# Batch 1's routed work in two units of one chunk each, with new orders on four engines

## The chip, the cores and the metric

The kernel runs on one core of one Trainium2 chip. The metric is the device time of one launch in microseconds (us). TensorE is called PE here, VectorE DVE, ScalarE ACT, GpSimd POOL and SyncE SP; each works through its own list of instructions in order and waits on semaphores.

## The reference

One transformer block on x of shape (2, 1024, 128), all in float32: causal attention with one head of 128, a residual and a layer norm, then a mixture of experts and a second residual and layer norm.

```
scores = softmax(xt @ gate_w.T)
idx    = top_k(scores + gate_bias, 2)
weights = scores at idx
for e in range(8):
    gate_e = sum(where(idx == e, weights, 0))
    y += gate_e * ((silu(xt @ w1[e].T) * (xt @ w3[e].T)) @ w2[e].T)
z = (silu(xt @ sw1.T) * (xt @ sw3.T)) @ sw2.T      # two shared experts
out = layernorm(x1 + y + z)
```

Each of the 2048 tokens goes to two of eight experts; all go through the two shared ones.

## The kernel before, in words

**Pieces.** The 2048 tokens are 16 tiles of 128 rows (g = 0 to 15), 4 chunks of 512 (f = 0 to 3) and 2 batches of 1024. Batch 0 is chunks 0 and 1, batch 1 is chunks 2 and 3.

**Attention** (g = 0 to 15). PE makes the scores of tile g + 1, DVE takes the row maximum (`row_max`, L527), ACT the exponential (`exp`, L406), PE transposes the probabilities (L893), ACT or DVE copies them out (`pT_out`), PE multiplies with V (`attend`, L915). DVE then adds the residual (`norm1_sum`, L560) and takes mean and variance. POOL raises the variance to the power -0.5 (`rstd1_tile`, L301), and DVE applies the norm (L577), which gives x1.

**Router**, once for each chunk when its four x1 tiles are there. PE transposes x1 (L923), ACT copies it out, PE multiplies with the gate (`logits`, L929), DVE subtracts the maximum (`router_centre`), ACT takes the exponential (`router_exp`, L428), DVE finds the two best experts (`router_top`, L594 to L612), PE counts for each token how many before it chose the same expert (`ranks`, L937 to L946), and DVE turns this into a row number (`router_slots`, L617 to L626). POOL then scatters the x1 rows to a region for each expert in DRAM (`scatter`, L325; eight indirect DMAs for each chunk).

**Routed work**, once for each batch. Rows of one expert are taken 128 at a time, as a tile. With up to 2048 rows a batch, 8 first tiles (one for each expert) and at most 15 more tiles are made, 23 in all. The number of more tiles is fixed when the program is built; which expert each serves stands in a table that DVE makes from the counts (`tile_table`, L635 to L650). Four tiles are a group: 2 groups of first tiles and 4 of more tiles (the last of three). For the groups of more tiles DVE copies the chosen experts' weights together (`pick_w`, L689 to L693). For each group SP loads the rows (L251, L261), PE transposes them (L958), multiplies up (`up`, L988), ACT takes silu, DVE multiplies (`h_step`, L677), PE multiplies down (`down`, L1011), ACT copies out and stores to DRAM (`y_store`, L456).

**Order.** The list `STEPS` sets the order of the feed-forward work: the two shared experts on chunk 0, the six groups of batch 0, the shared ones on chunk 1, the six groups of batch 1, the shared ones on chunks 2 and 3. PE, ACT and DVE all follow it; DVE's other work is put between its `h_step(j)` by hand, and so is POOL's.

**Return.** When all results of a batch are stored and the row numbers are there (`y_rows`), POOL gathers them (`gather`, L336; eight indirect DMAs for each chunk). DVE adds them, weighted, to the shared result (`routed_sum`, L709), takes mean and variance (`norm2_stats`), POOL the power (`rstd2_tiles`, L307), DVE applies the norm (`norm2_apply`, L727) and SP stores the output in six parts (L266).

Of the kernel before, what the change touches and what calls it, by code (L numbers as in the profile page):

```python
# [5 lines left out]
def attention_moe_block(nc, x, xT_in, w_att, cols_in, rows_in, w1T_in, w3T_in, w2T_in, out):  # L6
# [25 lines left out]
    MORE = (TOPK * S - 1) // P  # L32
    TILES = E + MORE
    FG = E // CT
    MG = -(-MORE // CT)
    RG = FG + MG
# [18 lines left out]
    def group_of(g, k):  # L55
# [13 lines left out]
    Z_USES = ([("s", 0)] + [("r", n) for n in range(RG)] + [("s", 1)] + [("r", n) for n in range(RG, B * RG)]  # L69
              + [("s", 2), ("s", 3)])  # L70
# [4 lines left out]

    def tiles_of(n):
        return CT if n % RG < FG else min(CT, MORE - CT * (n % RG - FG))

    def more_no(n):

        b, k = divmod(n, RG)
        return MG * b + k - FG if k >= FG else None

    def group_no(m):
        return RG * (m // MG) + FG + m % MG

# [5 lines left out]
    ys_dram = [nc.dram_tensor(f"ys_scratch{b}", (TILES * P, D), f32, kind="Internal").ap() for b in range(B)]  # L92

    with ExitStack() as ctx:
# [12 lines left out]
        region_no = sb("region_no", [P, E], i32)  # L107
        row_base = sb("row_base", [P, E], i32)
        skip_base = sb("skip_base", [P, E], i32)
        upto = sb("upto", [P, E, E])  # L110
        tile_no = sb("tile_no", [P, MORE], i32)
# [48 lines left out]
        count = sb("count", [P, B, E], i32)  # L160
# [3 lines left out]
        past = sb("past", [P, MORE, E])  # L164
        past_n = sb("past_n", [P, MORE, E])
        tile_e = sb("tile_e", [P, MORE])
        tile_0 = sb("tile_0", [P, MORE])
        tile_in = sb("tile_in", [P, MORE])
        table = sb("table", [P, B, 2, MORE], i32)
        skip = sb("skip", [P, B, E])  # L170
# [14 lines left out]
        act_dummy = sb("act_dummy", [P, 4])  # L185
        y2 = y1
# [25 lines left out]
        scattered = [sem(f"scattered{b}") for b in range(B)]  # L212
# [9 lines left out]
        var2_ready, rstd2_ready, o_ready, stored = sem("var2_ready"), sem("rstd2_ready"), sem("o_ready"), sem("stored")  # L222

# [3 lines left out]
        def _(sp):  # L227
# [17 lines left out]
            def load_x(n):  # L245
                if n >= RING:
                    sp.wait_ge(xsT_made, n - RING + 1)
                rows_in = xs_dram[n // RG]
                if more_no(n) is None:
                    e0 = CT * (n % RG)  # L250
                    sp.dma_start(x_in[:, n % RING, :, :],  # L251
                                 rows_in[0:E * S, :].rearrange("(e s) d -> e s d", s=S)[e0:e0 + CT, 0:P, :]
                                 .rearrange("e p d -> p e d")).then_inc(x_loaded[n % RING], 16)
                    return
                b, k = divmod(more_no(n), MG)
                _, first_rows = nc.values_load_multi_w_load_instructions(
                    table[0:1, b, 0, CT * k:CT * k + tiles_of(n)], engines=[mybir.EngineType.SP], min_val=0,
# [5 lines left out]
            def store(k):  # L263
                sp.wait_ge(o_ready, k + 1)
# [4 lines left out]
            for b in range(B):  # L269
                sp.wait_ge(scattered[b], 16 * NT // B * TOPK)  # L270
                for k in range(RG):
                    if k == FG:
                        sp.wait_ge(table_ready, b + 1)
                    load_x(RG * b + k)
            for k in range(len(PARTS)):
                store(k)
# [3 lines left out]
        def _(pool):  # L280
# [39 lines left out]
            def scatter(f, t):  # L320
# [3 lines left out]
                for k in range(TOPK):  # L324
                    nc.gpsimd.indirect_dma_start(  # L325
                        xs_dram[f // 2], bass.IndirectOffsetOnAxis(slots[:, f, k, t:t + 1], 0),
                        x1[:, CT * f + t, :], None).then_inc(scattered[f // 2], 16)

            def gather(f, t):
                if t == 0:  # L330
                    b = f // 2
                    pool.wait_ge(rows_y_ready, f + 1)
                    for k in range(YRING):
                        pool.wait_ge(y_stored[k], 16 * len(range(k, RG * (b + 1), YRING)))
                for k in range(TOPK):
                    nc.gpsimd.indirect_dma_start(  # L336
                        y_back[:, f, t, k, :], None, ys_dram[f // 2],
# [9 lines left out]
            nc.gpsimd.iota(region_no[:, :], pattern=[[S, E]], base=0, channel_multiplier=0)  # L347
            nc.gpsimd.iota(row_base[:, :], pattern=[[P - S, E]], base=0, channel_multiplier=0)
            nc.gpsimd.iota(skip_base[:, :], pattern=[[-P, E]], base=(E - 1) * P, channel_multiplier=0)
            nc.gpsimd.iota(tile_no[:, :], pattern=[[1, MORE]], base=0, channel_multiplier=0)  # L350
# [3 lines left out]
            for g in range(1, NT):  # L354
# [10 lines left out]
            for t in range(1, CT):  # L365
                scatter(2, t)
            for t in range(CT):
                scatter(3, t)
            for f in (0, 1):
# [3 lines left out]
            for t in range(CT):  # L373
                gather(2, t)
# [7 lines left out]
        def _(act):  # L382
# [69 lines left out]
            def y_store(n):  # L452
                b, k = divmod(n, RG)
                w = tiles_of(n)
                act.wait_ge(z_free, Z["r", n] + 1)
                act.dma_start(ys_dram[b][CT * P * k:CT * P * k + P * w, :].rearrange("(t p) d -> p t d", p=P),  # L456
                              y_out[:, n % YRING, 0:w, :]).then_inc(y_stored[n % YRING], 16)

# [7 lines left out]
            for g in range(NT):  # L466
                if g == 7:
                    kq_later(1, 2)
                if g == 10:
                    x1T_out(1)  # L470
# [16 lines left out]
                if g == 9:  # L487
                    v_later(1, 1)
                if g == 15:
# [6 lines left out]
                if g == 11:  # L496
# [626 lines left out]
```

## Time and profile before

| | us |
|---|---|
| median of 3 runs (lowest, highest) | 169.25 (168.62, 170.38) |
| the profiled execution | 168.43 |
| its span, first to last instruction | 166.7 |
| mean granted TensorE clock | 0.923 |

The profiled execution's time is its span and 1.73 us around it. It lies 0.82 us under the median of the three runs. Starts in the rows are us from the span's start.

### The profile page before, as it was taken

How to read it: one execution, taken by the hardware profiler on the slowest of the kernel's cores; microseconds unless marked ns; L12 is line 12 of the kernel's file. 1: busy time of each engine (PE TensorE's matmuls, PEld its weight loads, DVE VectorE, ACT ScalarE, POOL GpSimd, SP SyncE). 2: the span in 40 equal slices, each digit the busy share in tenths (PEclk: the TensorE clock that was granted, in tenths of full speed). 3: DMA queues.
4: the chain of work that ended last, by engine and by line, in shares of the span. 5: the costliest groups of instructions: out<-in, count | busy, mean ns of one | idle time of the engine just before them, and what ended most of it. 6: DMA issues, size and time to landing. Idle time of an engine off the chain costs nothing.

```text
span 166.7 us, 2769 instructions
## 1 busy us (share of the span) xinstructions
PE 124.7 (75%) x843; PEld 97.8 (59%) x843; DVE 105.9 (64%) x420; ACT 60.6 (36%) x122; POOL 82.5 (49%) x109
## 2 busy tenths in 40 slices
PE   6799998987699699795399999879999996000000
PEld 2367676866568369654399998479998464000000
DVE  4058773639877967956807877765735996296560
ACT  3255447341353346624613554514564411000000
POOL 3005241041168487888714770067777277877620
PEclk9999999999999999999969999999999999855555
DMA  4899999980001111115443345735547413241130
GB/s 123 265 338 293 418 421 427 421 371 12 0 22 47 33 31 53 47 40 165 125 115 95 110 141 152 213 112 149 158 126 172 127 37 86 73 110 47 45 104 8
DMA packets 22719, 24.32 MB, mean 146 GB/s; under 512 B 2224, under 2 KB 19760, under 8 KB 21680
## 3 DMA queue, kind: packets, MB, share of 16 engines
q1 hardware_dynamic: 14144, 16.65, 29.3%
q0 software_dynamic: 2048, 4.20, 9.0%
q10 hardware_dynamic: 6512, 3.29, 6.8%
q8 instruction: 7, 0.11, 0.3%
q14 instruction: 8, 0.07, 0.2%
HBM read 9.45 MB, written 14.68 MB: 145 GB/s over the span
## 4 chain that ended last, share of the span: by engine, by line
PE 44%; POOL 18%; DVE 14%; issue 11%; DMA 4%; ACT 3%; DVEq 2%; POOLq 0%; ACTq 0%
PE ps_s L988 11%; POOL y_back L336 9%; POOL xs_scratch L325 6%; PE ps_s L878 6%; PE ps_z L915 5%; PE ps_z L1011 5%; DMA watt<-in_w_att_dram 3%; PE ps_m L849 3%; PE ps_z L1007 3%; PE ps_t L958 2%; PE ps_m L853 2%; PE ps_m L929 2%; PE ps_t L893 2%; POOL rstd L307 2%; DVEq L689 2%
## 5 line engine op out<-in xcount | busy, mean ns | idle before, releaser
L336 POOL DMA_INDIRECT y_back<-ys_scratch,rows_y x32 | 30.7, 961 | 19.5 <-DMA ys_scratch<-y_out 10.4
L325 POOL DMA_INDIRECT xs_scratch<-x,slots x32 | 31.8, 995 | 14.3 <-issue 8.4
L301 POOL TENSOR_TENSOR rstd<-ve,minus_half 128x1 f32<-128x1 f32 x16 | 9.3, 580 | 36.9 <-DVE ve L573 36.8
L915 PE MATMUL ps_z<-v,pT 128*128 128x128 f32 x144 | 19.2, 279 | 2.3 <-ACT pT L415 1.5
L915 PEld LDWEIGHTS ps_z<-v,pT 128*128 128x128 f32 x144 | 17.6, 192 | 5.2 <-ACT pT L415 3.2
L406 ACT ACTIVATE probs<-ps_s,negmax 128x128 f32<-128x128 f32 (+7 forms) x16 | 11.9, 742 | 23.9 <-DVE negmax L527 23.9
L677 DVE TENSOR_TENSOR h<-silu,ps_s 128x512 f32<-128x512 f32 (+1 forms) x20 | 13.3, 671 | 8.8 <-PE ps_s L988 4.6
L878 PE MATMUL ps_s<-kT,qT 128*128 128x512 f32 (+3 forms) x48 | 18.4, 494 | 0.0
L527 DVE TENSOR_REDUCE negmax<-ps_s 128x1 f32<-128x128 f32 (+7 forms) x16 | 12.1, 755 | 8.4 <-PE ps_s L880 8.3
L442 ACT ACTIVATE silu<-ps_s 128x512 f32<-128x512 f32 (+1 forms) x20 | 11.8, 588 | 12.8 <-PE ps_s L981 9.8
L981 PE MATMUL ps_s<-x1T,ws 128*128 128x512 f32 x32 | 15.0, 596 | 0.3 <-DVE h L677 0.3
L988 PE MATMUL ps_s<-xsT,w_in 128*128 128x128 f32 x120 | 14.8, 276 | 0.2 <-DVE w_in L693 0.2
L988 PEld LDWEIGHTS ps_s<-xsT,w_in 128*128 128x128 f32 x120 | 14.0, 192 | 0.4 <-issue 0.4
L693 DVE COPY w_in<-we 128x384 f32 x30 | 9.3, 372 | 3.0 <-issue 2.4
L435 ACT COPY xsT<-ps_t 128x512 f32<-128x512 f32 (+1 forms) x12 | 6.7, 567 | 12.1 <-PE ps_t L958 9.1
L560 DVE SCALAR_TENSOR_TENSOR xs<-ps_z,rinv,xs 128x128 f32<-128x128 f32 x16 | 5.5, 346 | 8.7 <-PE ps_z L915 8.6
L988 PE MATMUL ps_s<-xsT,we 128*128 128x128 f32 x64 | 8.9, 300 | 2.5 <-issue 2.5
L449 ACT COPY y_out<-ps_z 128x512 f32<-128x512 f32 (+1 forms) x12 | 6.8, 568 | 11.0 <-PE ps_z L1011 11.0
L878 PEld LDWEIGHTS ps_s<-kT,qT 128*128 128x128 f32 x48 | 7.9, 190 | 4.6 <-issue 4.3
L1007 PEld LDWEIGHTS ps_z<-ws,h 128*128 128x128 f32 x64 | 8.2, 206 | 4.0 <-DVE h L677 3.5
L415 ACT COPY pT<-ps_t 128x512 f32<-128x512 f32 (+3 forms) x20 | 9.0, 476 | 4.2 <-PE ps_t L893 4.2
L893 PE MATMUL ps_t<-ident,probs 128*128 128x128 f32 x72 | 10.5, 273 | 0.0
(131 smaller groups left out, 217.6 us busy)
## 6 DMA issues: line engine op xcount, KB each, us to landing
xs_scratch<-y_back SPq DMA_DIRECT2D x2, 4160.0 KB, 20.1
ys_scratch<-y_out ACTq DMA_DIRECT2D x10, 256.0 KB, 2.2
x_in<-xs_scratch SPq DMA_DIRECT2D x30, 64.0 KB, 1.8
x_in<-xs_scratch SPq DMA_DIRECT2D x4, 256.0 KB, 3.5
out_dram<-xs SPq DMA_DIRECT2D x3, 256.0 KB, 2.4
xT<-in_xT_dram SPq DMA_DIRECT2D x2, 256.0 KB, 4.8
xT<-in_xT_dram SPq DMA_DIRECT2D x1, 512.0 KB, 9.1
we<-in_w1T_dram SPq DMA_DIRECT2D x1, 512.0 KB, 6.4
```

The lines of the kernel that those rows point to most:

```text
L325: nc.gpsimd.indirect_dma_start(xs_dram[f // 2], bass.IndirectOffsetOnAxis(slots[:, f, k, t:t + 1], 0), x1[:, CT * f + t, :], None).then_in ...
L336: nc.gpsimd.indirect_dma_start(y_back[:, f, t, k, :], None, ys_dram[f // 2], bass.IndirectOffsetOnAxis(rows_y[:, f, k, t:t + 1], 0)).then_ ...
L406: nc.scalar.activation(probs[:, g % 2, 0:w], ps_s[:, g % 2, 0:w], ACT.Exp, bias=negmax[:, g:g + 1], accum_out=rowsum[:, g:g + 1]).then_inc ...
L442: nc.scalar.activation(silu[:, j % 2, 0:w], ps_s[:, j % 2, 0:w], ACT.Silu).then_inc(silu_ready, 1)
L527: nc.vector.tensor_reduce(negmax[:, g:g + 1], ps_s[:, g % 2, 0:(g % ST + 1) * P], AX.X, ALU.max, negate=True).then_inc(negmax_ready, 1)
L677: nc.vector.tensor_tensor(h[:, j % 4, 0:w], silu[:, j % 2, 0:w], ps_s[:, j % 2, C:C + w], ALU.mult).then_inc(h_ready, 1)
L878: mm(ps_s[:, g % 2, k0:k1], qT[:, b, P * i:P * (i + 1)], kT[:, b, k0:k1], start=True, stop=k1 != (i + 1) * P)
L893: last = nc.tensor.transpose(ps_t[:, n % 2, P * (j - j0):P * (j - j0 + 1)], probs[:, g % 2, P * j:P * (j + 1)], ident[:, :])
L915: last = mm(ps_z[:, P * t:P * (t + 1)], pT[:, g % 2, P * j:P * (j + 1)], v[:, ST * b + j, :], start=j == 0, stop=j == i)
L981: mm(ps_s[:, j % 2, C * w:C * (w + 1)], ws[w][:, P * s:P * (s + 1)], x1T[:, n], start=True, stop=True).then_inc(made, 1)
L988: last = mm(ps_s[:, j % 2, C * w + P * t:C * w + P * (t + 1)], weights(n, t)[:, P * w:P * (w + 1)], xsT[:, n % 2, P * t:P * (t + 1)], star ...
L1007: last = mm(ps_z[:, P * t:P * (t + 1)], h[:, (j - 1 + k) % 4, P * t:P * (t + 1)], ws[2][:, P * k:P * (k + 1)], start=k == 0, stop=k == SH - 1)
```

## The change

Batch 1's routed work becomes two units, chunk 2 and chunk 3, so that there are three units: batch 0, chunk 2, chunk 3. Each has its own tables, tiles, results in DRAM and semaphore on which SP waits for the scatters. A unit of one chunk has up to 1024 rows, so 8 first tiles and at most 7 more: 15 tiles, 4 groups. In all there are 23 + 15 + 15 = 53 tiles in 14 groups; before, there were 46 in 12. The two chunks share batch 1's regions; chunk 3's rows start 512 rows into each.

Orders change as follows. The routed groups of chunk 2 follow those of batch 0 at once, and the shared experts on chunk 1 come after them. Chunk 1's router runs one tile of attention earlier. Batch 0's table is made inside attention (at g = 14). The gate weights are taken in a step of their own (`router_gates`). Chunk 0's shared down product goes ahead of the first routed up. ACT no longer loads a table between chunk 3's exponential and the first xsT copies. At the end ACT applies chunk 2's norm in two passes (`centred`, `scaled`) in DVE's place.

```diff
-    MORE = (TOPK * S - 1) // P
+    UNITS = [(0, 1), (2,), (3,)]
+    MORE = [(TOPK * C * len(chunks) - 1) // P for chunks in UNITS]
...
-    STEPS = ([("s", 0, s) for s in range(SH)] + [("r", n, 0) for n in range(RG)]
-             + [("s", 1, s) for s in range(SH)] + [("r", n, 0) for n in range(RG, B * RG)]
+    STEPS = ([("s", 0, s) for s in range(SH)] + [("r", n, 0) for n in range(RG0[2])]
+             + [("s", 1, s) for s in range(SH)] + [("r", n, 0) for n in range(RG0[2], NR)]
              + [("s", f, s) for f in (2, 3) for s in range(SH)])
...
-            for b in range(B):
-                sp.wait_ge(scattered[b], 16 * NT // B * TOPK)
-                for k in range(RG):
+            for u in range(NU):
+                sp.wait_ge(scattered[u], 16 * CT * len(UNITS[u]) * TOPK)
+                for k in range(RG[u]):
...
-                if g in (NT - 4, NT - 3):
-                    scatter(1, 2 * (g - NT + 4))
-                    scatter(1, 2 * (g - NT + 4) + 1)
-                if g == NT - 2:
-                    scatter(2, 0)
...
+                if g == NT - 5:
+                    scatter(1, 0)
+                if g == NT - 4:
+                    scatter(1, 1)
+                    scatter(1, 2)
+                if g == NT - 3:
+                    scatter(1, 3)
...
-            for f in (0, 1):
+            for f in (0, 1, 2):
                 for t in range(CT):
                     gather(f, t)
             rstd2_tiles(0)
-            for t in range(CT):
-                gather(2, t)
             rstd2_tiles(1)
...
+            def centred(k):
+                t0, t1 = PARTS[k]
+                act.wait_ge(mean2_ready, 1)
+                for g in range(t0, t1):
+                    last = nc.scalar.activation(y2[:, g, :], y2[:, g, :], ACT.Identity, bias=less_mean[:, g - t0:g - t0 + 1])
+                last.then_inc(centred_ready, 1)
...
-                    nc.scalar.activation(act_dummy[:, 3:4], warm[:, 0:1], ACT.Silu)
...
+                if g == 14:
+                    tile_table(0)
...
+                    if g == 15:
+                        router_gates(2)
...
-                if kind == "r" and n == RG:
-                    transpose_x_in(RG)
-                    down(j - 1)
-                if kind == "r" and 0 < n and n + 1 < B * RG and n + 1 != RG:
+                    down(1)
+                if kind == "r" and 0 < n and n + 1 < NR:
                     transpose_x_in(n + 1)
                 up(j)
-                if j > 1 and not (kind == "r" and n == RG):
+                if j > 2:
                     down(j - 1)
```

The first place is the end of POOL's list: rows on xs_scratch are scatters, rows on y_back gathers, rstd 128x4 is the power of four tiles of the second norm. Before:

```order
L301 TENSOR_TENSOR rstd<-ve,minus_half 128x1
L325 DMA xs_scratch<-x,slots 8320x128 x2
L301 TENSOR_TENSOR rstd<-ve,minus_half 128x1
L325 DMA xs_scratch<-x,slots 8320x128 x14
L336 DMA y_back<-ys_scratch,rows_y 128x128 x16
L307 TENSOR_TENSOR rstd<-ve,minus_half 128x4
L336 DMA y_back<-ys_scratch,rows_y 128x128 x8
L307 TENSOR_TENSOR rstd<-ve,minus_half 128x4
L336 DMA y_back<-ys_scratch,rows_y 128x128 x8
```

Changed:

```order
L345 DMA xs_scratch<-x,slots 8320x128 x2
L321 TENSOR_TENSOR rstd<-ve,minus_half 128x1 x2
L345 DMA xs_scratch<-x,slots 8320x128 x16
L356 DMA y_back<-ys_scratch,rows_y 128x128 x24
L327 TENSOR_TENSOR rstd<-ve,minus_half 128x4 x2
L356 DMA y_back<-ys_scratch,rows_y 128x128 x8
```

The powers of tiles 14 and 15 stand ahead of all of chunk 2's scatters, chunk 2's gathers follow those of batch 0 with nothing between, and two powers stand ahead of chunk 3's gathers.

The second place is DVE's list from chunk 3's logits to the first routed `h_step` (h, the last row but one before, the last row in the changed list); lmax and cent are `router_centre`, TENSOR_LOAD and COPY w_in are `pick_w`. Before:

```order
L677 TENSOR_TENSOR h<-silu,ps_s 128x512
L583 TENSOR_REDUCE lmax<-ps_m 128x4
L584 TENSOR_TENSOR cent<-ps_m,lmax 128x32
L594 TENSOR_REDUCE esum<-expo 128x4
...
L612 TENSOR_REDUCE gates<-picked 128x8
L699 TENSOR_TENSOR xs<-ps_z,x 128x512
L617 TENSOR_TENSOR slot_no<-ps_m,region_no 128x32
...
L677 TENSOR_TENSOR h<-silu,ps_s 128x512
L689 TENSOR_LOAD table
```

Changed:

```order
L716 TENSOR_TENSOR h<-silu,ps_s 128x512
L619 TENSOR_REDUCE lmax<-ps_m 128x4
L620 TENSOR_TENSOR cent<-ps_m,lmax 128x32
L729 TENSOR_LOAD table
...
L733 COPY w_in<-we 128x384
L630 TENSOR_REDUCE esum<-expo 128x4
...
L650 TENSOR_REDUCE gates<-picked 128x8
L655 TENSOR_TENSOR slot_no<-ps_m,region_no 128x32
...
L716 TENSOR_TENSOR h<-silu,ps_s 128x512
```

The first weights are picked ahead of chunk 3's choice of experts, and the shared sum (L699), which waits for PE, no longer stands ahead of chunk 3's row numbers.

The third place is PE's list after the last group of batch 0's first products; ps_s<-xsT is an up product, ps_z<-w_in,h or we,h a down product, ps_s<-x1T,ws the shared experts. Before:

```order
L988 MATMUL ps_s<-xsT,w_in 128x128 x6
L1011 MATMUL ps_z<-w_in,h 128x128 x4
L981 MATMUL ps_s<-x1T,ws 128x512 x2
L1011 MATMUL ps_z<-w_in,h 128x128 x3
L981 MATMUL ps_s<-x1T,ws 128x512 x2
```

Changed:

```order
L1013 MATMUL ps_t<-ident,x_in 128x128 x4
L1043 MATMUL ps_s<-xsT,w_in 128x128 x6
L1066 MATMUL ps_z<-w_in,h 128x128 x4
L1013 MATMUL ps_t<-ident,x_in 128x128 x4
L1043 MATMUL ps_s<-xsT,we 128x128 x8
L1066 MATMUL ps_z<-w_in,h 128x128 x3
```

Ahead of batch 0's last down product (x3) stand two transposes of chunk 2's groups and one routed up product, in place of one shared up product.

## Rows read from the trace of the kernel before

**Rows 1.** The page: granted clock in tenths, 40 slices of 4.17 us.

```profile
PEclk9999999999999999999969999999999999855555
```

**Rows 2.** The chain of waits in order of time: start, length, what.

```profile
79.85 2.54 issue
82.39 3.10 PE ps_s L988 x16
...
161.18 0.34 DVE xs L727
```

**Rows 3.** POOL's timeline: start, length, instruction, idle before and its end.

```profile
89.52 0.96 POOL L325 DMA_INDIRECT xs_scratch<-x,slots  x1 [5.72 <-DVE slots L626]
...
98.46 1.02 POOL L325 DMA_INDIRECT xs_scratch<-x,slots  x1 [0.30 <-issue]
109.09 1.00 POOL L336 DMA_INDIRECT y_back<-ys_scratch,rows_y  x1 [9.62 <-DMA ys_scratch<-y_out]
...
127.98 0.95 POOL L336 DMA_INDIRECT y_back<-ys_scratch,rows_y  x1 [0.30 <-issue]
132.11 1.05 POOL L307 TENSOR_TENSOR rstd<-ve,minus_half 128x4 f32<-128x4 f32 x1 [3.18 <-DVE ve L721]
133.98 1.01 POOL L336 DMA_INDIRECT y_back<-ys_scratch,rows_y  x1 [0.82 <-DMA ys_scratch<-y_out]
...
145.15 1.07 POOL L336 DMA_INDIRECT y_back<-ys_scratch,rows_y  x1 [0.19 <-issue]
...
154.04 0.94 POOL L336 DMA_INDIRECT y_back<-ys_scratch,rows_y  x1 [0.30 <-issue]
```

**Rows 4.** PE's timeline, as Rows 3.

```profile
46.88 0.66 PE L923 MATMUL ps_m<-ident,x 128*128 128x128 f32 x4 [0.30 <-DVE x L577]
...
69.91 2.02 PE L915 MATMUL ps_z<-v,pT 128*128 128x128 f32 x16 [0.65 <-DVE xs L560]
...
76.53 0.66 PE L923 MATMUL ps_m<-ident,x 128*128 128x128 f32 x4 [1.16 <-DVE x L577]
...
92.05 2.02 PE L988 MATMUL ps_s<-xsT,w_in 128*128 128x128 f32 x16 [0.23 <-DVE w_in L693]
...
95.24 1.95 PE L988 MATMUL ps_s<-xsT,w_in 128*128 128x128 f32 x16
...
105.55 1.88 PE L981 MATMUL ps_s<-x1T,ws 128*128 128x512 f32 x4
...
109.44 2.05 PE L1007 MATMUL ps_z<-ws,h 128*128 128x128 f32 x16 [1.57 <-DVE h L677]
```

**Rows 5.** DVE's timeline, as Rows 3.

```profile
62.40 1.22 DVE L527 TENSOR_REDUCE negmax<-ps_s 128x1 f32<-128x1024 f32 x1 [1.09 <-PE ps_s L880]
...
66.46 0.19 DVE L594 TENSOR_REDUCE esum<-expo 128x4 f32<-128x32 f32 x1 [0.23 <-ACT expo L428]
...
76.39 0.17 DVE L635 TENSOR_SCALAR n_tiles<-count 128x8 int32<-128x8 int32 x1
...
79.03 0.68 DVE L677 TENSOR_TENSOR h<-silu,ps_s 128x512 f32<-128x512 f32 x1
...
80.33 0.19 DVE L594 TENSOR_REDUCE esum<-expo 128x4 f32<-128x32 f32 x1 [0.30 <-ACT expo L428]
...
82.63 0.19 DVE L610 TENSOR_TENSOR any<-chosen 128x32 bf16<-128x32 f32 x1
...
90.56 1.35 DVE L693 COPY w_in<-we 128x384 f32 x4 [0.65 <-issue]
...
159.01 0.73 DVE L709 SCALAR_TENSOR_TENSOR xs<-y_back,gates,xs 128x128 f32<-128x128 f32 x2
```

**Rows 6.** ACT's timeline, as Rows 3.

```profile
64.76 0.96 ACT L415 COPY pT<-ps_t 128x512 f32<-128x512 f32 x2
...
81.72 1.05 ACT L435 COPY xsT<-ps_t 128x512 f32<-128x512 f32 x2
```

**Rows 7.** The gathers' own view (L336): time from issue to landing.

```profile
DMA to landing us min/median/max: 2.4/2.5/3.2
```

More of the change, by code:

```diff
@@ L26, in attention_moe_block @@
     assert D == P and S == 2 * C and B == 2 and SH == 2
-    MORE = (TOPK * S - 1) // P
-    TILES = E + MORE
+    UNITS = [(0, 1), (2,), (3,)]
+    NU = len(UNITS)
+    UNIT_OF = [u for u, chunks in enumerate(UNITS) for _ in chunks]
+    MORE = [(TOPK * C * len(chunks) - 1) // P for chunks in UNITS]
     FG = E // CT
-    MG = -(-MORE // CT)
-    RG = FG + MG
+    MG = [-(-more // CT) for more in MORE]
+    RG = [FG + m for m in MG]
+    RG0 = [sum(RG[:u]) for u in range(NU + 1)]
+    MG0 = [sum(MG[:u]) for u in range(NU + 1)]
+    NR = RG0[NU]
+    ROW0 = [0, 0, C]
     RING = 7
@@ L91, in attention_moe_block @@
     xs_dram = [nc.dram_tensor(f"xs_scratch{b}", (REGION, D), f32, kind="Internal").ap() for b in range(B)]
-    ys_dram = [nc.dram_tensor(f"ys_scratch{b}", (TILES * P, D), f32, kind="Internal").ap() for b in range(B)]
+    ys_dram = [nc.dram_tensor(f"ys_scratch{u}", ((E + MORE[u]) * P, D), f32, kind="Internal").ap() for u in range(NU)]
     with ExitStack() as ctx:
@@ L500, in _ @@
                 kind, n, s = STEPS[j]
-                if kind == "r" and n + 1 < B * RG and n + 1 != RG:
+                if kind == "r" and n + 1 < NR:
                     xsT_out(n + 1)
+                if kind == "r" and n == 0:
+                    nc.scalar.activation(act_dummy[:, 3:4], warm[:, 0:1], ACT.Silu)
                 silu_step(j)
@@ new lines, in tile_table @@
+                nc.vector.tensor_reduce(tile_e[:, 0:more], past[:, 0:more, :], AX.X, ALU.add)
+                link(nc.vector.tensor_tensor(past_n[:, 0:more, :], past[:, 0:more, :],
+                                             n_tiles[:, :].unsqueeze(1).to_broadcast([P, more, E]), ALU.mult))
+                link(nc.vector.tensor_reduce(tile_0[:, 0:more], past_n[:, 0:more, :], AX.X, ALU.add))
+                nc.vector.tensor_scalar(table[:, u, 1, 0:more], tile_e[:, 0:more], float(E - 1), None, ALU.min)
@@ L939, in ranks @@
                     last = mm(ps_m[:, E * k:E * CT], ones16[:, :], now[:, 0:E * (CT - k)], start=False,
-                              stop=k == CT - 1 and f % 2 == 0)
-                if f % 2:
+                              stop=k == CT - 1 and f != 1)
+                if f == 1:
                     for t in range(CT):
                         mm(ps_m[:, 0:CT * E], ones16[:, :],
-                           any16[:, f - 1, t:t + 1, :].to_broadcast([P, CT, E]), start=False, stop=t == CT - 1)
-                    for t in range(2 * CT):
-                        last = mm(ps_m[:, CT * E:CT * E + E], ones16[:, :], any16[:, f - 1 + t // CT, t % CT, :],
-                                  start=t == 0, stop=t == 2 * CT - 1)
+                           any16[:, 0, t:t + 1, :].to_broadcast([P, CT, E]), start=False, stop=t == CT - 1)
+                if f:
+                    tiles = [(c, t) for c in UNITS[UNIT_OF[f]] for t in range(CT)]
+                    for k, (c, t) in enumerate(tiles):
+                        last = mm(ps_m[:, CT * E:CT * E + E], ones16[:, :], any16[:, c, t, :],
+                                  start=k == 0, stop=k == len(tiles) - 1)
                 last.then_inc(m_made, 1)
```

241 lines of the change are left out of this document (133 added, 108 removed).

## The prediction

> **What bounds the kernel now.** I read the page's slices first: the granted clock of TensorE, at 10 tenths or just under it for most of the span, is at 5 for the last five slices [rows 1], so PE has gone quiet some 20 us before the end and another engine carries it. The chain of waits ends with the last norm at 161.18, done at 161.52 [rows 2]; the span runs 5.18 us beyond that, to 166.7, for the last store and the closing waits. POOL's timeline tells the rest [rows 3]. Its gathers run in three trains. Batch 0's 16 start at 109.09, after a 9.62 us wait for the results to be stored, and the last is issued at 127.98: 18.89 us for 15 steps, 1.26 us each. Then POOL stands, with one power of 1.05 us in it, until batch 1's results are stored: chunk 2's gathers start at 133.98, chunk 3's at 145.15, and the last one is issued at 154.04. Of the 5.05 us from 128.93 to 133.98 only that power is work. The end is therefore set by when the first gather can start, by how many steps of 1.26 us stand in the queue, and by that hole.
>
> Upstream, PE stands for 2.54 us from 79.85 and its next 16 products take 3.10 us [rows 2], where the same kind at 95.24 takes 1.95 [rows 4]: the granted clock falls in that slice [rows 1]. The wait is for ACT's xsT copies at 81.72 [rows 6], behind two function-table loads and chunk 3's exponential, and that exponential stands behind DVE's table (76.39 to 79.03, 2.64 us [rows 5]).
>
> **Part by part, along the path to the first gather.**
>
> *Attention.* PE's transposes of chunk 1's x1 now stand ahead of the scores of tile 11. They cannot start before 46.88 [rows 4], so those scores and what follows slip; I carry 1.2 us of it to the scores of tile 15, since later waits on the router take up some. Batch 0's table (2.64 us) now stands ahead of tile 15's row maximum. Before, DVE idled 1.09 us there, at 62.40 [rows 5], so 1.55 shows. Together the row maximum is 2.7 us late (65.1). ACT's exponential of tile 15 and then its copies of tile 14 (0.96, before at 64.76 [rows 6]) follow, and chunk 2's exponential stands behind them: I get the start of that router's choice at 68.75 against 66.46 [rows 5], +2.3. The gate weights (about 0.5) now stand behind the residual that the last `attend` waits for, so `attend` of tile 15 starts at 69.91 [rows 4] + 1.85 = 71.75.
>
> *Start of the routed work.* From that attend to chunk 3's transposes it was 6.62 us, of which 1.16 waited for x1 [rows 4], because tile 15's power stood behind ten scatters of chunks 1 and 2. In the new list it does not; without the wait the transposes start at 77.2 (+0.7). From there to the end of PE's logits and first row transposes was 3.32 (76.53 to 79.85): 80.5. Then come the shared down product, 2.05 (as at 109.44 [rows 4]), the first routed up, 1.95, both without a stop and at full clock: 84.5, where ACT's copies are ready because no table load precedes them. DVE is then the later one: logits at about 79.6, `pick_w(0)` 2.4 (load and four copies, as round 90.56 [rows 5]), the choice 2.5 (from 80.33 to the end of `any` at 82.82 [rows 5]): 84.9. Ranks, four transposes, the second up and the first routed down add 4 us; the third up, that of the first picked group, starts at **88.9 against 92.05** [rows 4], 3.2 earlier. Chunk 3's row numbers come at about 86 and not at 89.5 [rows 3].
>
> *To the first gather.* Before, 17.04 us lay between 92.05 and 109.09 [rows 3, 4]. Ahead of batch 0's last result there is now one routed up (1.95) and two sets of four transposes (0.66 each, as at 76.53) in place of one shared up (1.88) [rows 4]: 1.4, and some 1.1 where they overlap. First gather: 88.9 + 17.04 + 1.1 = **107.0**.
>
> *The gathers.* 24 in one train: the last starts 23 x 1.26 later, at 136.0, and is issued at 136.9. Two powers (1.05 each [rows 3], 0.2 for the next issue): chunk 3's start at **139.2 against 145.15**. The last is issued 8.89 us later [rows 3], at 148.1.
>
> *Is the data there?* Chunk 2's results: four groups behind batch 0's, stored near 118, asked for at 127. Chunk 3's: 53 tiles in place of 46 cost PE 7 more tiles, about 0.78 us each from a group of 3.19 (92.05 to 95.24 [rows 4]), 5.5 us. Adding the up, down and shared products from 88.9 on gives the last routed down at 131 and its store landed at 134.4: 4.8 us ahead of 139.2. So the seven tiles are paid in PE's slack. Scatters of chunk 3 end near 96.5, PE wants those rows near 109.
>
> *The end.* The last gather lands 2.5 us after its start [rows 7], 150.6. From the same place before (159.01 [rows 5]) to the last norm's end (161.52) was 2.51: 153.1. DVE alone has about 13.3 us of work after its last `h_step` (near 140.2): two norms, chunk 2's sum and statistics, the last shared sum and chunk 3's parts, each as long as before and without their waits. That ends at 153.5, so the two are level. Add 5.18, and 0.4 for chunk 2's store, which now stands just ahead of the last one on SP: 159.0. ACT's two passes over chunk 2 take four norms off DVE. No row shows them; eight passes of 128 columns lie between two copies of 512 (1.05 [rows 6]) and eight of DVE's norms (0.34 each [rows 2], 2.7), and after chunk 2's power near 150 the second half ends by 151.5 either way. The four more constant tables that POOL makes at the start lie in its wait for the first variances and cost nothing.
>
> **Sum.** 166.7 - 7.7 = 159.0 of span, with the 1.73 around it 160.7. That is against the profiled execution's 168.43, which lies 0.8 under the median of 169.25; leaning a little to the median I say **161.0**.
>
> **A rule weighed.** In the trace, chunk 3's eight scatters run from 89.52 to 99.48, seven steps of 1.28 [rows 3], while DVE makes its copies of weights, 1.35 for four, from 90.56 on [rows 5]; the gathers with few copies beside them take 1.26. So copies and descriptor work go side by side here, at 0.02 a step. The Trainium skill, page "SBUF — State Buffer", section "A bandwidth-pool intuition that's wrong (but worth ruling out)", says otherwise: a float32 copy between two SBUF places holds the port that POOL needs to write its descriptors, and an indirect DMA of about 0.62 us then took 3.1. By that figure the 15 copies and norms that I put under the new gathers would cost some 37 us, an estimate, and the span would be 196 in place of 159.0; the trace does not agree.
>
> **Rivals.**
> 1. *The routed stream comes late.* DVE's list between the first two routed groups and batch 0's row numbers is nearly full by my count, 16 us of work in 15, and an exposed table load of 0.65 at each pick [rows 5] would make DVE the bound. For: DVE's idle before `h_step` is small there. Against: PE ran through 92 to 107 without a hole. If each of five picks adds 0.65, first gather and end are 3.3 late: 164. If PE falls more than 4.8 behind, chunk 3's store becomes the bound, with the same price per us. Chance 0.20.
> 2. *POOL starved by DVE's copies*, as a mechanism of this kernel: each of the seven last copies (0.35) and eight norms (0.3) under the gathers holds up the train for its own length, 4.9 us: 165.9. Chance 0.05; the rows above speak against it. The lock that the Trainium skill describes on that page would work in this way.
> 3. *Slower: the clock does not hold in attention.* Before, a PE wait of 2.54 was followed by a low granted clock [rows 1, 2] and one of 1.57 at 109.44 was not [rows 1, 4]. I count four new or longer waits from 45 us on (1.2, 1.3, 1.55, 0.9). Each that lowers the clock costs what that one cost, 1.15 on its first 16 products [rows 2, 4], and up to as much on the next 16, 2.3. All four together are 9.2 and give 169.9, already slower than before; if the clock stayed low from 46 to 77, PE's some 25 us of products there would double, and the time come near 180. I take 171. It decides whether waits of 1.2 to 1.55 already lower the clock; 1.57 did not. Chance 0.04.
>
> **Numbers.** My forecast, 157.5 to 163.5, has 0.68, and 0.03 is for less than that. Of rival 1's 0.20, where more than two thirds of DVE's work would have to be exposed to get there, 0.03 ends within 1% and 0.01 beyond; of rival 2's 0.05, 0.01 within. About 1% (1.7 us) is what a measurement of this kernel can tell from no change. The low end, 157, is attention costing nothing and the store hidden; the high end, **166.0**, takes in rivals 1 and 2. Faster 0.91, same 0.04, slower 0.05.
>
> **What would show it.** Right: one train of 24 gathers at 1.26 from about 107 with no wait inside, chunk 3's at about 139 with no wait for ys_scratch; no PE wait above 2 us between 76 and 90 and a clock of 1.00 there; the first picked up near 89. Wrong: a POOL gather that waits for y_out in the middle of the train (rival 1), steps well above 1.26 beside copies (rival 2), a granted clock below 1 before 77 (rival 3), or DVE's final sums starting later than their gathers land by more than 1 us.

## The result, and the profile after

| | before, us | after, us |
|---|---|---|
| median of 4 runs each (lowest, highest) | 169.22 (168.62, 170.38) | 164.57 (162.50, 165.02) |
| the profiled execution: time, span | 168.43, 166.7 | 162.50, 160.8 |
| mean granted clock in it | 0.923 | 0.950 |

The ratio after to before is 0.969 (95% interval 0.960 to 0.978); a second set gave 163.03 against 169.10, 0.966 (0.959 to 0.973). The median is 3.6 above the forecast's 161.0: above its 157.5 to 163.5 and inside the outer bounds, 157 and 166.0. The profiled execution is the fastest of its set: the forecast's 159.0 of span stands against 160.8 in it.

The page's granted clock, 40 slices of 4.02 us, to be read against [rows 1]:

```profile
PEclk9999999999999999969999999999999999999555
```

The low slice at 83 us is gone, three low slices are left at the end for five, and a new low slice stands at 68 to 72 us.

POOL's timeline of the changed kernel (start, length, instruction, idle before and what ended it), against [rows 3]:

```profile
109.41 1.00 POOL L356 DMA_INDIRECT y_back<-ys_scratch,rows_y  x1 [12.04 <-DMA ys_scratch<-y_out]
...
138.28 0.94 POOL L356 DMA_INDIRECT y_back<-ys_scratch,rows_y  x1 [0.30 <-issue]
139.25 2.04 POOL L327 TENSOR_TENSOR rstd<-ve,minus_half 128x4 f32<-128x4 f32 x2
141.47 1.01 POOL L356 DMA_INDIRECT y_back<-ys_scratch,rows_y  x1 [0.18 <-issue]
...
150.46 0.94 POOL L356 DMA_INDIRECT y_back<-ys_scratch,rows_y  x1 [0.30 <-issue]
151.42 2.28 POOL L327 TENSOR_TENSOR rstd<-ve,minus_half 128x4 f32<-128x4 f32 x3
154.50 0.72 POOL L327 TENSOR_TENSOR rstd<-ve,minus_half 128x1 f32<-128x1 f32 x1 [0.80 <-DVE ve L761]
```

24 gathers run in one train, 23 steps of 1.255 us, with no wait for results in it: the hole is closed. But the train starts no earlier than before (109.09), and chunk 3's gathers at 141.47, not 139.2.

PE's timeline, the same columns, against [rows 4]:

```profile
46.75 0.66 PE L976 MATMUL ps_m<-ident,x 128*128 128x128 f32 x4 [1.22 <-DVE x L613]
...
68.26 2.24 PE L968 MATMUL ps_z<-v,pT 128*128 128x128 f32 x14 [1.76 <-ACT pT L435]
70.29 1.91 PE L946 MATMUL ps_t<-ident,probs 128*128 128x128 f32 x8
...
72.88 2.06 PE L968 MATMUL ps_z<-v,pT 128*128 128x128 f32 x16 [0.48 <-ACT pT L435]
...
78.21 0.60 PE L976 MATMUL ps_m<-ident,x 128*128 128x128 f32 x4
...
81.31 1.95 PE L1062 MATMUL ps_z<-ws,h 128*128 128x128 f32 x16
83.09 1.95 PE L1043 MATMUL ps_s<-xsT,we 128*128 128x128 f32 x16
85.86 0.19 PE L990 MATMUL ps_m<-any,before 128*128 128x32 bf16 x1 [0.82 <-DVE any L646]
...
89.85 1.95 PE L1043 MATMUL ps_s<-xsT,w_in 128*128 128x128 f32 x16
```

From 78 to 90 us PE stands for no more than 0.82 us, and the first routed up takes 1.95 in place of 3.10 [rows 2]. The first picked group starts at 89.85: 2.2 earlier than in [rows 4], with 3.2 forecast. Just before the first gather, the queues of SP and ACT:

```profile
104.01 0.94 SPq L267 DMA_DIRECT2D x_in<-xs_scratch  x2
104.93 0.37 ACTq L476 DMA_DIRECT2D ys_scratch<-y_out  x1
```

and in the kernel before:

```profile
102.09 1.01 SPq L251 DMA_DIRECT2D x_in<-xs_scratch  x2
106.26 0.37 ACTq L456 DMA_DIRECT2D ys_scratch<-y_out  x1
```

Batch 0's last store is issued at 104.93 and the first gather starts 4.48 us later; before, it was 2.83 (106.26 to 109.09). Two row loads of 256 KB, chunk 3's, go out right ahead of it; before, two such loads went out 4.17 us ahead of it.

### The profile page after: what moved, and what is told of

Same layout as the page of the kernel before. It is cut to its first block, busy times and chain, and to the rows that moved or that the text cites. A ratio compares the mean times of both kernels' runs of the same rounds, so it can differ in the third digit from the quotient of the medians.

```text
span 160.8 us, 2908 instructions
## 1 busy us (share of the span) xinstructions
PE 128.9 (80%) x888; PEld 102.9 (64%) x888; DVE 108.5 (67%) x433; ACT 66.1 (41%) x136; POOL 82.5 (51%) x113
## 3 DMA queue, kind: packets, MB, share of 16 engines
q10 hardware_dynamic: 7440, 3.75, 8.2%
## 4 chain that ended last, share of the span: by engine, by line
PE 49%; POOL 17%; DVE 14%; issue 8%; DMA 4%; ACT 3%; DVEq 1%; POOLq 1%
POOL y_back L356 14%; PE ps_s L1043 9%; PE ps_z L968 9%; PE ps_s L931 6%; PE ps_z L1066 5%; PE ps_s L1036 3%; PE ps_m L902 3%; PE ps_t L946 3%; DMA watt<-in_w_att_dram 3%; POOL rstd L327 3%; PE ps_t L1013 2%; PE ps_m L906 2%; PE ps_m L982 2%; DVE negmax L563 1%; DVE xs L596 1%
## 5 line engine op out<-in xcount | busy, mean ns | idle before, releaser
L968 PE MATMUL ps_z<-v,pT 128*128 128x128 f32 x144 | 19.8, 284 | 3.6 <-ACT pT L435 3.6
L716 DVE TENSOR_TENSOR h<-silu,ps_s 128x512 f32<-128x512 f32 (+1 forms) x22 | 14.6, 666 | 8.6 <-ACT silu L462 3.9
L462 ACT ACTIVATE silu<-ps_s 128x512 f32<-128x512 f32 (+1 forms) x22 | 12.9, 585 | 11.8 <-PE ps_s L1036 9.9
L1043 PE MATMUL ps_s<-xsT,w_in 128*128 128x128 f32 x116 | 14.3, 275 | 0.0
L469 ACT COPY y_out<-ps_z 128x512 f32<-128x512 f32 (+1 forms) x14 | 7.9, 563 | 12.4 <-PE ps_z L1066 12.4
L1043 PE MATMUL ps_s<-xsT,we 128*128 128x128 f32 x96 | 11.7, 275 | 0.0
L455 ACT COPY xsT<-ps_t 128x512 f32<-128x512 f32 (+1 forms) x14 | 7.8, 562 | 9.5 <-PE ps_t L1013 5.1
L946 PE MATMUL ps_t<-ident,probs 128*128 128x128 f32 x72 | 11.4, 289 | 0.0
L1043 PEld LDWEIGHTS ps_s<-xsT,we 128*128 128x128 f32 x96 | 11.2, 192 | 0.0
```

What stands on the lines that cost most here:

```text
L462: nc.scalar.activation(silu[:, j % 2, 0:w], ps_s[:, j % 2, 0:w], ACT.Silu).then_inc(silu_ready, 1)
L716: nc.vector.tensor_tensor(h[:, j % 4, 0:w], silu[:, j % 2, 0:w], ps_s[:, j % 2, C:C + w], ALU.mult).then_inc(h_ready, 1)
L946: last = nc.tensor.transpose(ps_t[:, n % 2, P * (j - j0):P * (j - j0 + 1)], probs[:, g % 2, P * j:P * (j + 1)], ident[:, :])
L968: last = mm(ps_z[:, P * t:P * (t + 1)], pT[:, g % 2, P * j:P * (j + 1)], v[:, ST * b + j, :], start=j == 0, stop=j == i)
L1043: last = mm(ps_s[:, j % 2, C * w + P * t:C * w + P * (t + 1)], weights(n, t)[:, P * w:P * (w + 1)], xsT[:, n % 2, P * t:P * (t + 1)], star ...
```

## The experiments

All ten are timed in five rounds beside the kernel before. An early mark, PE's transposes of chunk 1's x1, stands at 46.1 to 46.9 us in some of their profiles and at 48.6 to 48.9 in others, so between profiles I compare intervals, not starts.

**The changed kernel again.**

> The changed kernel once more, as the common yardstick of this set. Every theory expects the time that it had: 164.6 us median against 169.2 for the kernel before, ratio 0.97. The profile should again show the first gather near 109.4, one train of 24 at 1.26 us, and one slice below full clock between 60 and 80 us.

163.03 us, ratio 0.966 (0.959 to 0.973). Its PE rows, and the windows of 4 us (busy time by engine, then PEclk) of this profile:

```profile
68.24 1.83 PE L968 MATMUL ps_z<-v,pT 128*128 128x128 f32 x14 [1.76 <-ACT pT L435]
...
71.66 2.05 PE L968 MATMUL ps_z<-v,pT 128*128 128x128 f32 x16 [0.42 <-ACT pT L435]
...
68.00:72.00 4.00, 3.35 (x33) 3.07 (x34) 3.31 (x24) 1.76 (x5) 3.48 (x4) 1.00 0.15 49
```

and the same window in the first profile of the changed kernel:

```profile
68.00:72.00 4.00, 3.74 (x23) 3.68 (x24) 3.29 (x24) 0.92 (x3) 3.47 (x4) 0.69 0.14 49
```

The same program, the same wait of 1.76 us ending at the same time, and the clock falls in one execution and holds in the other. Without the fall the last products of attention start at 71.66 and the first picked group at 88.63 (forecast 71.75 and 88.9). The low slice that I expected is not there. The Trainium skill, page "TensorE: Matmul & The Clock Gate", section "What's actually happening", says that the chip's watch over PE's activity runs freely and does not start with the kernel; two outcomes after one wait agree with that, though no run here shows the watch itself.

**Chunk 3's row loads later.**

```diff
                 for k in range(RG[u]):
...
+                    if u == 2 and k == 0:
+                        sp.wait_ge(y_stored[(RG0[1] - 1) % YRING], 16 * len(range((RG0[1] - 1) % YRING, RG0[1], YRING)))
                     load_x(RG0[u] + k)
```

> SP's two 256 KB row loads of chunk 3 wait until batch 0's last results are stored; nothing else is changed. Theory A (these loads, issued at 104.0 and 104.5, share the DMA engines with the store issued at 104.93 and make it land 4.5 us later in place of 2.8): the store lands by 107.9, the first gather starts near 107.9 in place of 109.4, and the whole comes out 1.5 us shorter, 163.0. PE wants chunk 3's rows at 110.3 and gets them near 110.8, which costs nothing. Rival B (the store is held up by the seven small loads before them, or by the engines' state in general): first gather stays at 109.4, time 164.6.

161.07 us, ratio 0.949 (0.942 to 0.956). SP's, ACT's and POOL's rows:

```profile
105.91 0.37 ACTq L478 DMA_DIRECT2D ys_scratch<-y_out  x1
108.02 0.94 SPq L267 DMA_DIRECT2D x_in<-xs_scratch  x2
108.84 1.06 POOL L358 DMA_INDIRECT y_back<-ys_scratch,rows_y  x1 [10.45 <-DMA ys_scratch<-y_out]
```

SP, which now waits for this store, is released 2.1 us after its issue, and the first gather comes 2.93 after it, in place of 4.48 and, in the repeated profile, 4.73:

```profile
103.70 0.37 ACTq L476 DMA_DIRECT2D ys_scratch<-y_out  x1
108.43 1.00 POOL L356 DMA_INDIRECT y_back<-ys_scratch,rows_y  x1 [12.40 <-DMA ys_scratch<-y_out]
```

From the first picked group to the first gather it is 18.00 us here and in the four later kernels with this edit 17.98 to 17.99; in the five profiles of kernels with the split and without the edit it is 19.56 to 19.85. Theory A holds. The Trainium skill, page "DMA: Bandwidth & Descriptors", section "Issuing engines are not separate DMA queues", says that transfers issued by different engines interleave on the same 16 DMA engines; the 1.6 us agree with it.

**One unit for batch 1.** The heads of all lists are the changed kernel's, the rest is the kernel before.

```diff
-    UNITS = [(0, 1), (2,), (3,)]
+    UNITS = [(0, 1), (2, 3)]
...
-            for f in (0, 1, 2):
+            for f in (0, 1):
                 for t in range(CT):
                     gather(f, t)
             rstd2_tiles(0)
+            for t in range(CT):
+                gather(2, t)
             rstd2_tiles(1)
...
-            centred(2)
-            scaled(2)
```

> The new orders up to batch 0's last group, with batch 1 as one unit again and the end of all lists as in the kernel before. Theory A (the split gives most of the gain, by closing the hole in POOL's list; the orders alone bring the start of the first picked group from 92.05 to 89.85): first gather 2.2 us earlier than before, 106.9, the hole before chunk 2's gathers back (about 5 us, for batch 1's results), time 169.2 - 2.2 = 167.0. Rival B (the orders bring nothing, since whatever they gain is lost again before the stores): 169.2. Rival C (the orders bring most of it): 165.

166.09 us, ratio 0.978 (0.970 to 0.987): by the medians the orders alone give 3.0 of the 6.1 us that the changed kernel gains in this set. That lies halfway between theory A's 167.0 and rival C's 165, so the time decides for neither. POOL's rows:

```profile
106.17 1.00 POOL L353 DMA_INDIRECT y_back<-ys_scratch,rows_y  x1 [9.82 <-DMA ys_scratch<-y_out]
...
127.72 1.05 POOL L324 TENSOR_TENSOR rstd<-ve,minus_half 128x4 f32<-128x4 f32 x1 [1.51 <-DVE ve L760]
129.68 1.11 POOL L353 DMA_INDIRECT y_back<-ys_scratch,rows_y  x1 [0.91 <-DMA ys_scratch<-y_out]
...
140.96 1.01 POOL L353 DMA_INDIRECT y_back<-ys_scratch,rows_y  x1 [0.18 <-issue]
...
156.32 0.59 POOL L324 TENSOR_TENSOR rstd<-ve,minus_half 128x1 f32<-128x1 f32 x1 [1.30 <-DVE ve L760]
```

Chunk 3's gathers start at 140.96, against 140.58 in the repeated profile of the changed kernel, whose first picked group starts 0.13 earlier. So the split, which closes the hole, moved this train by 0.4 us only (0.2 counted from chunk 1's transposes): its first gather is 2.26 later (108.43 against 106.17), and it has two powers and not one in front of chunk 3. With the late loads of the run before, chunk 3's gathers start 92.20 us after chunk 1's transposes, 1.9 earlier than with one unit (94.09). The remaining gain lies behind the gathers: the last power ends at 156.91 here and at 154.44 there. DVE's row shows what this edit brings back there:

```profile
151.85 1.12 DVE L766 TENSOR_SCALAR xs<-xs,mv,rstd 128x128 f32<-128x128 f32 x4 [2.16 <-POOL rstd L324]
```

Ahead of chunk 3's last sums DVE waits 2.16 us for the power of chunk 2's norm and then applies it, 3.3 us in all, where in the changed kernel ACT applies it. So theory A's reason, that closing the hole gives most of the gain, is not borne out; what the split gives with that norm on ACT in both kernels was not run.

**The table in one gap.**

```diff
-                if g == 14:
-                    tile_table(0)
...
             router_slots(2)
             router_counts(1)
+            tile_table(0)
             norm1_sum(NT - 1)
```

> Batch 0's table moves on DVE's list from tile 15's row maximum to the gap behind chunk 2's row numbers (1.76 us of idle at 73.2, before the last residual); nothing else is changed. Theory A (the table makes the row maximum 1.7 us late, PE then waits 1.76 us before its products of tile 14, and that wait is what lowers the granted clock, 1.1 us more): the wait shrinks below 0.5, the clock is at 1.00 throughout, the last products of attention start near 70.3 in place of 72.9; the table now delays the last x1 by 1.1, so the first picked group starts 1.5 earlier, 88.3, and the time is 163.0. Rival B (DVE's picks and not attention set the first picked group): 89.85 and 164.6 stay. Rival C (the clock falls on its own there): the products are at 71.2 and the time 164.

163.96 us, ratio 0.966 (0.960 to 0.972), no change. PE's rows and a window of 4 us:

```profile
72.12 2.02 PE L967 MATMUL ps_z<-v,pT 128*128 128x128 f32 x16
...
78.84 0.66 PE L975 MATMUL ps_m<-ident,x 128*128 128x128 f32 x4 [1.26 <-DVE x L613]
...
82.45 3.13 PE L1061 MATMUL ps_z<-ws,h 128*128 128x128 f32 x16
...
80.00:84.00 4.00, 3.83 (x24) 3.83 (x25) 1.30 (x6) 3.60 (x7) 3.09 (x4) 0.69 0.63 176
```

From chunk 1's transposes (48.64 here, 46.72 in the repeated profile) to the last products of attention it is 23.48 us in place of 24.94, and the wait of 1.76 is gone. But the last x1 is late, PE waits 1.26 for it, the clock falls behind that wait, and the next shared down takes 3.13 in place of 1.95. The first picked group is no earlier (42.54 us after those transposes, 41.91 there). Theory A had the gain in attention right and its use wrong.

**The table in halves, with the late loads.**

```diff
             router_counts(1)
+            table_first(0)
             norm1_sum(NT - 1)
...
             h_step(1)
+            table_last(0)
             router_centre(3)
```

> The late row loads of the run before, and batch 0's table in two halves: the first six of its operations in DVE's 1.76 us gap ahead of the last residual, the others behind the second h_step, where DVE idled 1.4 us. Theory A (putting the whole table into the first gap made attention 1.9 us shorter but the last x1 1.3 late, which PE then waited for; in halves both gaps hold it): the last products of attention start 1.9 earlier than in the changed kernel, no PE wait for x1 above 0.3 ahead of chunk 3's transposes, the first picked group at 86.7 and not 88.6, time 161.1 - 1.9 = 159.2. Rival B (the second half delays chunk 3's logits and choice by 0.8 or more and PE waits for that instead): 160. Rival C (the granted clock falls behind a PE wait once more): 161 in the executions where it does.

161.08 us, ratio 0.948 (0.942 to 0.954): like the late loads alone by time. The clock is at 1.00 from 60 to 90 us, chunk 3's transposes don't wait, and the first picked group starts 41.06 us after chunk 1's transposes in place of 41.91: 0.85 and not 1.9. That is nearer to rival B, though the time is not its 160: PE now waits 1.10 us for chunk 3's choice, 0.82 in the first profile of the changed kernel.

**Chunk 2's norm back on DVE.**

```diff
-            centred(2)
-            scaled(2)
...
+            norm2_apply(2)
             norm2_apply(3)
```

> The changed kernel with one part undone: chunk 2's second norm goes back from ACT to DVE, whose list it joins behind the last statistics. Theory A (at the end DVE and POOL's gathers are level, so DVE's work shows): the four norms, 1.1 us, come on top, 163.0 + 1.1 = 164.1. Rival B (the gathers alone set the end; DVE has 1.5 us of idle time between 147 and 153): 163.0 stays. Rival C (the norm waits for its power behind POOL's gathers, as it did with one unit, where DVE stood 2.16 us for it): 165.

164.21 us, ratio 0.958 (0.949 to 0.967). The median is above the changed kernel's and the ratio below it, so the time decides nothing. DVE's last row:

```profile
156.84 2.13 DVE L762 TENSOR_SCALAR xs<-xs,mv,rstd 128x128 f32<-128x128 f32 x8
```

Eight norms of 2.13 stand where four take 1.27 in the repeated profile, so DVE ends 0.86 us later. The span does not: from the first picked group to its end it is 71.4 us in both profiles (91.91 to 163.3 here, 88.63 to 160.0 there), and to the end of POOL's last power 65.8 in both. So the four norms cost nothing where they stand here. That is rival B's outcome, but not for its reason: what the end hangs on, the next runs show.

**No powers on POOL in the second norm.** On top of the late loads and the halves:

```diff
-            rstd2_tiles(0)
-            rstd2_tiles(1)
             for t in range(CT):
                 gather(3, t)
-            for k in range(2, len(PARTS)):
-                rstd2_tiles(k)
...
+                nc.scalar.activation(sd2[:, t0:t1], ve2[:, t0:t1], ACT.Sqrt).then_inc(root_ready, 1)
...
+                nc.vector.reciprocal(rstd2[:, g0:g1], sd2[:, g0:g1]).then_inc(rstd2_ready, 1)
```

> As the kernel with late loads and the table in halves, and without POOL's powers in the second norm: ACT takes the square root and DVE the reciprocal, and ACT applies chunk 0's and 1's norms too. Theory A (the two powers ahead of chunk 3's gathers cost 2.2 us there, and DVE, level with the gathers, loses its eight norms, 2.1 us): the 32 gathers run without a power between them, the last norm ends 2 us earlier, time 157.2. Rival B (ACT, with a table load of 1.28 and 24 passes of 0.32, becomes the bound): 159. Rival C (PE's last products set the end in DVE's list, so nothing at the end counts): 159.2, no change.

154.49 us, ratio 0.915 (0.910 to 0.920), 6.6 less than with the powers and far more than theory A's 2; no theory had it. The last norm ends 1.1 us earlier, counted from chunk 1's transposes; the span ends 2.15 us behind that norm and not 5.15, which is 3.0. Another 2.4 lies ahead of chunk 1's transposes (46.21, against 48.61 with the powers), at PE's first four products: 1.6 because they take 2.11 and not 3.75 us, which the clock at that moment decides (see the sum below), and 0.8 because they start at 5.11 and not at 5.87. They start early in all four kernels with this edit; why is not shown. Comparing the profiles then showed what no theory had: in all eight that end with a power on POOL the span ended 5.5 to 5.6 us after it. The next two runs test it.

**The same edit alone**, on the changed kernel:

> The changed kernel with nothing but the second norm's powers taken off POOL: ACT's square root and DVE's reciprocal instead, and ACT applies chunk 0's and 1's norms too (no late loads, table where the change put it). In all seven profiles so far that end with a power on POOL the span ends 5.54 to 5.60 us after that power ends, however long after the last output has landed (2.6 us in the changed kernel, 3.7 in the one before); without it, 0.6 us after the landing. Theory A (POOL's closing after a power sets the end of the span, and its powers also hold up chunk 3's gathers by 2.2): the last norm ends 2.4 earlier and the span 2.1 us after it in place of 5.2, 163.0 - 5.5 = 157.5. Rival B (the closing time has nothing to do with POOL's power): only the 2.4 of the norm, 160.6.

156.25 us, ratio 0.920 (0.916 to 0.925): theory A, with a time 1.2 below its forecast. The last norm ends 2.6 us earlier than in the repeated profile (152.23 against 154.83; 0.6 of it lies ahead of chunk 1's transposes), and the span 2.1 after it in place of 5.2.

**One useless power.**

```diff
             for t in range(CT):
                 gather(3, t)
+            pool.wait_ge(var2_ready, len(PARTS))
+            nc.gpsimd.tensor_tensor(unused[:, :], ve2[:, NT - 1:NT], minus_half[:, 0:1], ALU.pow)
```

> The kernel with late loads, table in halves and no powers on POOL, with one added: when the last variance is there, POOL raises it to the power once more, into a tile that nobody reads. Nothing waits for it. Theory A (the span ends about 5.57 us after POOL's last power): that power ends near 150.0, the span at 155.6 in place of 152.8, time 157.3 in place of 154.5. Rival B (an idle POOL's instruction costs nothing): 154.5.

157.52 us, ratio 0.929 (0.925 to 0.933): by the medians 3.0 more than without it, by the ratios 2.3, by the spans of the profiles 2.4. Its POOL row, with a span of 155.2:

```profile
149.10 0.60 POOL L399 TENSOR_TENSOR unused<-ve,minus_half 128x1 f32<-128x1 f32 x1 [3.71 <-DVE ve L781]
```

The power ends at 149.70, the last norm at 150.44, and the span 5.5 us after the power. Theory A.

The trace also shows what lies in between. The engines' closing instructions stand at line L108. POOLq and SPq are these engines' lists of waits and the like; then come count, length in ns (shortest, middle, longest) and first and last start. In the changed kernel:

```profile
L108 POOLq DRAIN  x1: 6078/6078/6078, 154.5 to 154.5; - x1
L108 SPq DRAIN  x1: 13/13/13, 158.7 to 158.7; - x1
```

and in the kernel without powers:

```profile
L108 POOLq DRAIN  x1: 14467/14467/14467, 136.2 to 136.2; - x1
L108 SPq DRAIN  x1: 13/13/13, 152.5 to 152.5; - x1
```

| kernel | POOL's last power ends | last norm ends | POOL's DRAIN ends | span ends | behind the power |
|---|---|---|---|---|---|
| before | 161.14 | 161.52 | 166.46 | 166.7 | 5.56 |
| one unit | 156.91 | 157.30 | 162.23 | 162.5 | 5.59 |
| after | 155.22 | 155.61 | 160.54 | 160.8 | 5.58 |
| late loads | 155.10 | 155.48 | 160.42 | 160.7 | 5.60 |
| one useless power | 149.70 | 150.44 | 155.00 | 155.2 | 5.50 |
| late loads, halves, no power | none (last gather 145.40) | 150.65 | 150.70 | 152.8 | |

POOL's closing DRAIN ends 5.3 us after POOL's last instruction in all twelve profiles, and not only after a power: where the last one is a gather it ends 5.3 us after that, at 150.70 in the last row. The span ends 0.2 us after the later of two, this DRAIN and SP's, which follows the landing of the last output (152.5 in the last row). So what counts is when POOL's last instruction ends, of whatever kind; the last gather is early enough.

**DVE's list at the end**, on the kernel without powers:

```diff
-            routed_sum(1)
-            norm2_stats(1)
             h_step(19)
+            routed_sum(1)
             h_step(20)
+            norm2_stats(1)
             shared_sum(2)
```

> The kernel with late loads, table in halves and no powers on POOL, with DVE's list changed at one place: chunk 1's sum goes behind h_step 19 and its statistics behind h_step 20, so that PE gets its last products earlier (DVE stood 1.55 and 1.08 us for PE there), and ACT centres chunk 1 after its last silu. Theory A (at the end DVE's work is the bound, and these 2.6 us of idle are in its chain): 154.5 - 2 = 152.5. Rival B (the gathers become the bound: DVE then waits for chunk 2's, 0.7 or more): 153.8. Rival C (chunk 1's gathers land too late for the new place): no change, 154.5.

154.21 us, ratio 0.909 (0.906 to 0.913), the lowest of all, though the interval meets that of the kernel without powers (0.910 to 0.920). The last `h_step` starts 1.4 earlier (136.89 against 138.27), the last norm 0.8. DVE now waits for gathers:

```profile
145.09 0.74 DVE L766 SCALAR_TENSOR_TENSOR xs<-y_back,gates,xs 128x128 f32<-128x128 f32 x2 [0.50 <-DMA y_back<-ys_scratch,rows_y]
```

With a second wait of 0.32 that is 0.82 us, for chunk 3's gathers where rival B had chunk 2's. It is nearest to rival B: DVE and the gathers are level again.

## Why it came out so, step by step

**Attention and start of the routed work.** The wait ahead of tile 11's scores (1.22), the row maximum of tile 15 (64.90) and the first routed up without a stop came as forecast. In the first profile the last products of attention are 1.1 late, and with them the first picked group 0.95 (89.85 against 88.9). That is rival 3 happening at one place: a wait of 1.76 with a low clock behind it. It decides by execution, and not at a length of wait as I had put it: of five profiles with this wait, two have the fall and three, the repeated one among them (88.63), do not. In the forecast's start of the routed work, DVE's terms add to 84.5; the 84.9 there takes in 0.4 for the centring, which it does not name. The choice was there at 85.81.

**To the first gather.** This is the step that was mis-sized. From the first picked group I added 17.04 and 1.1; it took 19.56. PE did what was counted, since with the late loads the same stretch is 18.00. What was missed is when SP comes to chunk 3's first rows: with their scatters done, it issues them at 104.01, right behind seven tile loads of chunk 2 (99.25 on), and so just ahead of the store that the first gather waits for. I had asked when PE would want those rows, not what their loads would meet.

**The gathers.** One train, steps of 1.26, two powers of 1.02 and the last one on time after its start: all as forecast, each 2.3 to 2.4 late by the two steps above. No gather waits for chunk 2's or 3's results (chunk 3's last store is issued at 132.58, wanted at 141.47), so the seven more tiles did lie in slack. Rival 1's late picks did not show, nor did rival 2's starved POOL: the steps are 1.255 in the mean, and 1.51 at most in both profiles of this kernel, with DVE's copies and norms beside them, so what the forecast weighed from the Trainium skill is not borne out here either (the page's price is that of a DMA which GpSimd issues, not of an indirect one in particular). What the forecast had no price for is how little the closed hole is worth by itself: the orders alone bring chunk 3's gathers from 145.15 to 140.96.

**The end.** The last norm ends at 155.61, 2.1 after the forecast's 153.5. The 5.18 us behind it I took from the kernel before and put down to the last store and the closing waits, with 0.4 for a further store. The number held, 5.19, but the reason was wrong, so this is luck: the useless power and POOL's DRAIN show that the span's end hangs on POOL's last instruction. In both kernels that is a power which ends 0.4 us before the last norm, which is why the sum could carry it over.

**Sum.** 159.0 + 0.95 (attention's clock) + 1.45 (the store's landing) - 0.6 (at the end, where DVE and gathers overlap and no store of 0.4 comes on top) = 160.8. The other executions are about 2 us slower than the profiled one. Four of the later profiles start the attention 1.9 us late, because PE's first four products take 3.75 to 3.78 us and not 1.98 to 2.11; that is the right size, but those other executions have no profile. What slows the products is, by the trace's record, the clock. In these four profiles the trace's record of TensorE's granted clock begins, at full clock, only at 9.46 to 10.49 us, in the eight others at 4.60 to 5.88; products ahead of it take about twice as long (0.95 us each against 0.49), as at the lower level, 1.2 GHz; where the record begins last, the next transposes are slow too (1.52 against 1.05). The windows read 1.00 there only because nothing is recorded before. What PE does first is the same in both groups: nine warm-up products (3.75 to 4.02 us) and then a wait of 0.60 to 0.68 us in the four, of none to 0.91 in the others. The times of one kernel fall into groups of this distance: the late loads' six are 160.00 to 160.24 and 161.89 to 163.17, and the profiled one, with the slow products, took 162.38. So this too seems to be decided by execution, though no kernel has a profile of both kinds.

## What to carry to other kernels

When a change moves a queue's transfers, ask what they will share the DMA engines with: here two loads that nobody needed yet made a store on the critical path land 1.6 us later, and one wait put it right. Closing a hole in a queue is worth only what its start and its new items leave of it (0.4 us here, of a hole of 3.5 from 126.20 to 129.68 with one unit). Look once at what the span's end hangs on: with the end of every kernel at a constant distance behind one engine's last instruction, that instruction is on the critical path, even when nobody waits for its result, and work elsewhere that ends within that distance costs nothing (the four norms above).

## What was not expected of the hardware

- POOL's closing DRAIN ends 5.30 to 5.32 us after POOL's last instruction, power or gather, in all twelve profiles, and the span cannot end before it: 5.5 to 5.6 us after a last power, however early the last output has landed. Where the last instruction is a gather, 6.6 to 7.4 us before the end, the span ends 2.1 behind the last norm.
- One wait of 1.76 us in one program is followed by a granted clock of 0.69 in one execution and of 1.00 in another; of the five profiles whose kernels have this wait, two show the fall.
- The first four products of the program take 1.98 to 2.11 us in eight profiles, where the record of full clock begins at 4.60 to 5.88 us, and 3.75 to 3.78 in four, where it begins at 9.46 to 10.49.
- A store of 192 KB lets POOL's waiting gather start 2.9 us after its issue, or 4.5 to 4.8 with two loads of 256 KB issued within the microsecond before it.
